# One attention-and-experts block on one core: masks, casts, maxima and logits rearranged

**Profiler page.** How to read it: one execution, slowest core, us unless ns; L and a number is a source line. 1 busy time by engine, 2 the same in 40 slices (tenths; PEclk the granted TensorE clock), 3 DMA queues, 4 the chain that set the end, 5 groups by cost and what they waited for, 6 DMA issues and landing times. The chain is left out here.

```text
span 747.8 us, 22799 instructions
## 1 busy us (share of the span) xinstructions
PE 676.6 (90%) x9058; PEld 580.7 (78%) x9058; DVE 534.6 (71%) x1464; ACT 413.4 (55%) x864; POOL 349.4 (47%) x365
## 2 busy tenths in 40 slices
PE   7789889899999898999987888799999999999995
PEld 6557668677777686777775765499999999999994
DVE  6767658988889889888785556457776577775662
ACT  3326657666667676666674561255664565654550
POOL 5303104446344354454443341235677666776656
PEclk8858999999999999999999789889999999999998
DMA  7934995856165263571543433475666666676411
GB/s 203 248 89 125 270 213 164 238 168 181 60 178 142 88 184 95 165 196 49 151 142 113 142 127 120 137 258 167 206 208 227 209 216 219 193 242 196 132 48 45
DMA packets 99051, 122.57 MB, mean 164 GB/s; under 512 B 8973, under 2 KB 87912, under 8 KB 98962
## 3 DMA queue, kind: packets, MB, share of 16 engines
q1 hardware_dynamic: 79186, 92.88, 42.2%
q0 software_dynamic: 6656, 17.89, 6.4%
q10 hardware_dynamic: 13120, 10.55, 5.5%
HBM read 64.31 MB, written 28.45 MB: 124 GB/s over the span
## 5 line engine op out<-in xcount | busy, mean ns | idle before, releaser
L868 ACT ACTIVATE p_t<-bank 128x512 f32<-128x512 f32 x128 | 76.2, 596 | 78.3 <-PE bank L674 78.1
L1682 DVE SCALAR_TENSOR_TENSOR h_l<-bank,h_h 128x320 fp32r<-128x320 f32 x128 | 62.3, 487 | 74.1 <-ACT h_h L1643 69.6
L1255 POOL TENSOR_TENSOR parts<-rest,parts 128x512 bf16<-128x512 f32 x32 | 37.3, 1164 | 98.1 <-DVE parts L930 98.1
L1564 PE MATMUL bank<-h_h,w_h 128*128 128x320 f32 x256 | 80.5, 314 | 1.9 <-DVE h_l L1682 0.7
L1564 PE MATMUL bank<-xt_h,w_h 128*128 128x320 f32 x256 | 80.6, 315 | 1.4 <-DVE xt_l L1677 1.4
L1564 PE MATMUL bank<-xt_h,w_l 128*128 128x320 f32 x256 | 80.3, 314 | 0.0
L1564 PE MATMUL bank<-xt_l,w_h 128*128 128x320 f32 x256 | 80.2, 313 | 0.0
L1564 PE MATMUL bank<-h_l,w_h 128*128 128x320 f32 x256 | 79.1, 309 | 0.0
L1564 PE MATMUL bank<-h_h,w_l 128*128 128x320 f32 x256 | 79.1, 309 | 0.0
L1076 DVE TENSOR_REDUCE nmx<-bank 128x4 f32<-128x384 f32 x128 | 66.4, 548 | 13.9 <-PE bank L641 13.4
L832 ACT ACTIVATE bank<-mask_k 128x512 f32<-128x512 bf16 x126 | 75.6, 600 | 0.7
(11 more groups left out here) (260 smaller groups left out, 1915.0 us busy)
## 6 DMA issues: line engine op xcount, KB each, us to landing
q_stack_or_weights<-in_L_ffn_w SPq DMA_DIRECT2D x32, 1024.0 KB, 7.4
q_stack_or_weights<-parts SPq DMA_DIRECT2D x96, 128.0 KB
expert_in<-zero ACTq DMA_DIRECT2D x20, 515.0 KB
k_stack_or_last_rows<-parts SPq DMA_DIRECT2D x48, 128.0 KB, 2.4
k_stack<-parts SPq DMA_DIRECT2D x48, 128.0 KB, 2.4
residual<-expert_in SPq DMA_DIRECT2D x16, 259.0 KB
xin<-in_L_attn_x SPq DMA_DIRECT2D x8, 512.0 KB, 6.1
xg<-expert_in SPq DMA_DIRECT2D x16, 256.0 KB
```

Of the source, the lines that this page charges most:

```text
L868: nc.scalar.activation(p_t[slot % NPT][:, :], S2[slot % 2][:, :], ACT.Exp).then_inc(exp_ready.sem, 1)
L1255: g.tensor_tensor(parts[m][:, 2, :], rest[m % 2][:, :], parts[m][:, 1, :], ALU.subtract).then_inc(p3_ready.sem, 1)
L1564: last = mm(dst, l, r, start=(n == 0), stop=(n == len(terms) - 1))
L1682: v.scalar_tensor_tensor(h_l[:, m, :], UP[m % NU][:, 0:CAP], 0.0, h_h[:, m, :].bitcast(F32), ALU.max, ALU.subtract).then_inc(h_split.sem, 1)
```

**Starting point.**

| | before |
|---|---|
| time, median of 3 | 745.99 us (745.61 to 748.89) |
| time of the profiled execution | 749.56 us |
| its span | 747.8 us |
| TensorE busy | 676.6 us, 90% |
| VectorE busy | 534.6 us, 71% |
| ScalarE busy | 413.4 us, 55% |
| GpSimd busy | 349.4 us, 47% |
| granted TensorE clock, mean | 0.951 |

**Task.**

```python
# local attention: blocks of 64 queries see 128 keys
mask = base[None, :, :] & blk0
sc = jnp.einsum('bhnid,bhnjd->bhnij', Qb, Kw) / np.sqrt(D).astype(np.float32)
sc = jnp.where(mask[None, None], sc, -jnp.inf)
p = jax.nn.softmax(sc, axis=-1)
...
# latent attention: keys and values pooled over 8 tokens to 64 latents
GK = _pool_to_latents(x @ wgk)...
GV = _pool_to_latents(x @ wgv)...
...
# router
logits = tokens @ gate_w.T            # 16 experts
probs = jax.nn.softmax(logits, axis=-1)
expert_idx = jnp.argmax(probs, axis=-1)
locations = jnp.cumsum(mask, axis=0) - 1
```

**Modification.**

- `scores_q`: the score products now come first, with start on the first tile; the masks are added behind them, and for the outer thirds of each 96 keys only (4 matmuls of 256 columns where there were 4 of 384), with one further matmul of 32 columns for the first block.
- The second bf16 part of Q and K is cast by ScalarE at the end of the slot instead of by VectorE.
- VectorE takes the maxima of two heads in one instruction over banks 0 and 1; heads 4 and 5 now both go in slot 12.
- The logits: new job `D.GL` (slot 12) uses the gate, padded to 32 columns, as weights in four column groups and gives logits with experts on partitions; ScalarE copies them out; `D.LG` (now slot 13) transposes them.
- The pooled tokens are stored once, not twice; `job_GV` runs twice the matmuls, in two column groups.
- Two small VectorE additions of the router become one.
- Ahead of the expert stage 13 filler matmuls run instead of 8, and 5 more behind the first transposes.

```diff
-    12: ["C.PR0", "D.LG"],
-    13: ["C.PR1"],
+    12: ["C.PR0", "D.GL"],
+    13: ["C.PR1", "D.LG"],
...
-S1_NEXT = {10: [0, 1], 11: [2, 3], 12: [4], 13: [5], 14: [6, 7], 15: [8, "M0"], 16: [9, 10]}
+S1_NEXT = {10: [0, 1], 11: [2, 3], 12: [4, 5], 14: [6, 7], 15: [8, "M0"], 16: [9, 10]}
...
                     def job_GV(job, b, p, m):
                         r = bank(job)
                         for k in range(KD):
-                            last = mm(r[:, 0:LD], hbar[:, k, :, :], wgv_s[:, k, :], start=(k == 0), stop=(k == KD - 1))
+                            for i in range(2):
+                                last = mm(r[i * NL:(i + 1) * NL, 0:LD], hbar[:, k, :], wgv_s[:, k, :], start=(k == 0), stop=(k == KD - 1))
...
+                    def job_GL(job, b, p, j):
+
+                        r = bank(job)
+                        pe.wait_ge(h2t_ready.sem, h2t_ready.at(b, 2))
+                        for k in range(KD):
+                            for t in range(NT):
+                                last = mm(r[32 * t:32 * t + 32, 0:P], gate_t[:, k, :], d_t[:, k, t * P:(t + 1) * P],
+                                          start=(k == 0), stop=(k == KD - 1), skip_group_check=True)
+                        last.then_inc(ring_full, 1)
+
                     def job_LG(job, b, p, j):
                         r = bank(job)
-                        pe.wait_ge(h2t_ready.sem, h2t_ready.at(b, 2))
-                        for t in range(NT):
-                            for k in range(KD):
-                                last = mm(r[:, t * E:(t + 1) * E], d_t[:, k, t * P:(t + 1) * P], gate_t[:, k, :],
-                                          start=(k == 0), stop=(k == KD - 1))
-                        last.then_inc(ring_full, 1)
+                        pe.wait_ge(gl_ready.sem, gl_ready.at(b, 1))
+                        tr(r[:, 0:P], gl_s[:, :], ident[:, :]).then_inc(ring_full, 1)
...
                         r = s1_bank(b, h)
-                        for a in range(P // QB):
-                            mm(r[QB * a:QB * a + QB, 0:NT * SEEN], ident_b[:, QB * a:QB * a + QB], mask_q[:, :, :], start=True, stop=False,
-                               skip_group_check=True)
                         for w in range(S // QB):
                             t, a = divmod(w, P // QB)
-                            last = mm(r[QB * a:QB * a + QB, t * SEEN:(t + 1) * SEEN], q_st[p][0:KS_ROWS, h, w * QB:(w + 1) * QB],
-                                      k_st[p][0:KS_ROWS, h * S + w * QB:h * S + w * QB + SEEN], start=False, stop=(w == S // QB - 1),
-                                      skip_group_check=True)
+                            mm(r[QB * a:QB * a + QB, t * SEEN:(t + 1) * SEEN], q_st[p][0:KS_ROWS, h, w * QB:(w + 1) * QB],
+                               k_st[p][0:KS_ROWS, h * S + w * QB:h * S + w * QB + SEEN], start=(t == 0), stop=False,
+                               skip_group_check=True)
+
+                        def thirds(ap):
+                            return ap.rearrange("p (t c j) -> p t c j", t=NT, c=SEEN // QB)
+
+                        mm(r[0:QB, QB:2 * QB], ident_b[:, 0:QB], mask_q[:, 0, QB:2 * QB], start=False, stop=False, skip_group_check=True)
+                        for a in range(P // QB):
+                            last = mm(thirds(r[QB * a:QB * a + QB, 0:NT * SEEN])[:, :, 0:3:2, :], ident_b[:, QB * a:QB * a + QB],
+                                      thirds(mask_q[:, :, :].rearrange("p t j -> p (t j)"))[:, :, 0:3:2, :], start=False,
+                                      stop=(a == P // QB - 1), skip_group_check=True)
                         last.then_inc(s1_full.sem, 1)
...
+                    def job_GL(job, b, p, j):
+                        r = full(job)
+                        nc.scalar.activation(gl_s[:, :], r[:, 0:P], ACT.Copy).then_inc(gl_ready.sem, 1)
...
+                    def second_part(b, m):
+                        act.wait_ge(rest_ready.sem, rest_ready.at(b, m + 1))
+                        nc.scalar.activation(parts[m][:, 1, :], rest[m % 2][:, :], ACT.Copy).then_inc(p2_ready.sem, 1)
+
                     def tail(kind, s, c, slot):
+                        for m, name in enumerate(("A.Q0", "A.K0", "A.Q1", "A.K1")):
+                            if name in SLOT_JOBS[slot] and (s, name) in JOB_AT:
+                                second_part(s + 1, m)
...
                     def part_rest(job, b, m, scale):
...
-                        dve.wait_ge(rest_ready.sem, rest_ready.at(b, m + 1))
-                        v.tensor_copy(parts[m][:, 1, :], rest[m % 2][:, :]).then_inc(p2_ready.sem, 1)
...
-                        v.tensor_scalar(to[:, :, ROW_T], rows[:, :, ROW_T], float(S), None, ALU.add)
-                        v.tensor_scalar(to[:, :, ROW_G], rows[:, :, ROW_G], 4.0, None, ALU.add)
+                        v.tensor_tensor(to[:, :, ROW_T:ROW], rows[:, :, ROW_T:ROW], bc(row_step[:, :].unsqueeze(1), [P, NT, 2]), ALU.add)
...
+                    def take_two(b, h):
+
+                        n = S1_ORDER.index(h)
+                        assert n % 2 == 0 and S1_ORDER[n + 1] == h + 1
+                        dve.wait_ge(s1_full.sem, s1_full.at(b, n + 2))
+                        v.tensor_reduce(nmx[:, :, h:h + 2].rearrange("p t h -> p h t"),
+                                        pair[:, :].rearrange("p (n c) -> p n c", n=2)[:, :, 0:NT * SEEN].rearrange("p n (t j) -> p n t j", t=NT),
+                                        AX_X, ALU.max, negate=True).then_inc(s1_free.sem, 2)
...
-                    for _ in range(8):
-                        mm(YA[0][:, 0:P], ident[:, :], ident[:, :], start=True, stop=True)
+                    def keep_busy(n):
+
+                        for _ in range(n):
+                            mm(YA[0][:, 0:P], ident[:, :], ident[:, :], start=True, stop=True)
+
+                    keep_busy(13)
                     transpose_rows(0, 0, 0)
+                    keep_busy(5)
```

More of the change, by code:

```diff
@@ L156, in load_w2 @@
             sp.dma_start(w2_f[p][:, :, :], w2[e].rearrange("(m p) n -> p m n", p=P)).then_inc(w2_in[p].sem, 16)
-        ps = [top.enter_context(nc.psum_tensor(f"bank{i}", [P, 512], F32)) for i in range(8)]
+        pair = top.enter_context(nc.psum_tensor("bank0_and_1", [P, 1024], F32))
+        ps = [pair[:, 0:512], pair[:, 512:1024]] + [top.enter_context(nc.psum_tensor(f"bank{i}", [P, 512], F32)) for i in range(2, 8)]
         att = ExitStack()
@@ L196, in adaln_moe_kernel @@
             rout_s, wout_s = sb("rout_s", [P, D]), sb("wout_s", [P, KD, D])
-            gate_t = sb("gate_t", [P, KD, E])
+            gate_t = sb("gate_t", [P, KD, 32])
+            gl_s = sb("logit_rows", [P, P])
             xin = sb("xin", [P, NT, D])
@@ L263, in adaln_moe_kernel @@
             hT_h, hT_l = sb("hT_h", [P, KD, S], F32R), sb("hT_l", [P, KD, S], F32R)
-            hbar = sb("hbar", [P, KD, 2, NL])
+            hbar = sb("hbar", [P, KD, NL])
             mod_b = sb("mod_b", [P, 2, KD])
@@ L316, in adaln_moe_kernel @@
             turn = sb("turn", [1, 1])
+            row_step = sb("row_step", [P, 2])
             lg = sb("lg", [P, NT, E])
@@ L363, in adaln_moe_kernel @@
             scattered = sig("scattered", NT, 16)
+            gl_ready = sig("logit_rows_ready", 1)
             loc_ready = sig("loc_ready", 1)
@@ L366, in adaln_moe_kernel @@
             ones_set = sem("ones_rows_set")
-            blanks, N_BLANKS = sem("buffers_blanked"), 16
+            blanks, N_BLANKS = sem("buffers_blanked"), 18
             c_inn, wq_in, wk_in = sem("cond_in"), sem("wq_in"), sem("wk_in")
@@ L380, in rows_head @@
                 return w_.rearrange("p k (g r h) -> p (k g) r h", g=2, r=HD)
-            hbar_chain = sig("hbar_chain", KD)
             gate_chain, mx_chain = sig("gate_chain", 1), sig("max_chain", 8)
@@ L389, in adaln_moe_kernel @@
             read_by = {"A.GQ": (gq_ready, 1), "A.GK": (gk_ready, 1), "A.GV": (gk_ready, 2), "C.RP": (remt_ready, 1),
-                       "D.LG": (lg_ready, 1), "D.LOC": (loc_ready, 1)}
+                       "D.GL": (gl_ready, 1), "D.LG": (lg_ready, 1), "D.LOC": (loc_ready, 1)}
             for i in range(2):
@@ L531, in job_GK @@
                         for k in range(KD):
-                            last = mm(r[:, 0:NL], wgk_s[:, k, :], hbar[:, k, 0, :], start=(k == 0), stop=(k == KD - 1))
+                            last = mm(r[:, 0:NL], wgk_s[:, k, :], hbar[:, k, :], start=(k == 0), stop=(k == KD - 1))
                         last.then_inc(ring_full, 1)
@@ L759, in _ @@
                                    "R": job_R, "PR": job_PR, "RP": job_RP, "RO": job_RO, "LT": job_LT, "OT": job_OT,
-                                   "WO": job_WO, "H": job_H, "LG": job_LG, "LOC": job_LOC}, head))
+                                   "WO": job_WO, "H": job_H, "GL": job_GL, "LG": job_LG, "LOC": job_LOC}, head))
                 @block.scalar
@@ L882, in _ @@
```

(18 more changed lines are left out.)

**After the run.** Slower: a run takes 1.2% more time than it did.

The changed kernel took 755.94 us (median of 4 runs, 753.18 to 756.65) against 745.8 us before (744.99 to 748.89). The ratio is 1.0123, with a 95% interval of 1.0091 to 1.0155: the change made the kernel slower by 10.1 us. The profiled execution took 756.37 us with a span of 754.6 us; the one of before took 749.56 us, which is 3.8 us above its median. So the two traces show only 6.8 us of the difference, and the other 3.3 us can be placed in no stretch.

A forecast was written before the change was run, and what follows sets the result against it. TensorE was taken to set the pace in the attention stage: 0.7 + 1.1 + 1.2 - 0.5 = 2.5 us a step, times 7 is 17.5 us, plus about 1 us, 18.5 us in all. Forecast 728 us, between 718 and 739.

The forecast's parts named there:

- about 1 us besides: Outside the seven mid steps: about 1 us more gained for the masks of batch 0 and the clock at the expert stage's start.
- That shortens the waits for the maxima; I count 1.2 us a step: Attention mid steps: 3.4 us less VectorE work shortens TensorE's waits for the maxima, gaining 1.2 us a step.
- The saving of VectorE work: Attention mid steps: VectorE loses casts 2.3 us, paired maxima 0.7 us and small ones 0.4 us, together 3.4 us.
- The pairs' own share: VectorE in mid steps: seven pairs of maxima save about 0.1 us on each 0.55 us, 0.7 us.
- The way to the other side: Slots 2 and 3: ScalarE waits delay over 3 us a step, paired maxima free banks late; about 752 us; slower 0.03.
- a delay on ScalarE: Slots 2 and 3: ScalarE, in order, waits for VectorE's rest, delaying masks and exponentials by over 3 us a step.
- The work taken from TensorE: Attention mid steps: TensorE loses 0.7 us by the masks and 1.1 us by the logits in each step.
- the masks of a head: Score products: a third fewer mask columns, less an extra small matmul, save about 0.045 us, times 16 heads 0.7 us.
- the logits with the transpose: Logits in mid steps: eight matmuls in four column groups and a transpose take about 0.8 us, not 1.88; 1.1 us less.
- TensorE sets the pace: Attention mid steps: TensorE, busy 35.4 to 35.6 us of 38, is the bound, partly idling for VectorE's maxima.
- the full clock of the middle steps: Attention mid steps: TensorE was described at full granted clock; no term was given for a change there.
- The casts on ScalarE: Slots 2 and 3: two casts stand ahead of setting the next mask, charged with 0.5 us a step.

**Why the prediction was wrong.**

Forecast were 728 us, a gain of 18.5 us (2.5 us in each of seven steps and about 1 us besides), and a chance of 0.92 for faster. Measured were 755.94 us against 745.8, slower by 10.1 us.

**The main cause: the maxima by pairs took away the alternation of two banks.** One VectorE instruction over both score banks can start only when both are full, and frees both only at its end. Put alone into the kernel before, the pairs made it 8.4 us slower (754.23 us); taken alone out of the changed kernel, they gave 6.6 us back (749.35 us). Most of what the traces show of it lies in the prologue, where little else fills TensorE. Two heads took 1.50 us there before, 2.45 us after the change and 2.61 us with the pairs alone; in the changed kernel with the pairs undone it was 1.42 us, at the same granted clock of 0.5. In all, the stretch up to the pooling of batch 1 became 5.9 us longer with the pairs alone and 3.4 us shorter with the pairs undone. The step of the prediction that failed is "That shortens the waits for the maxima; I count 1.2 us a step": it took the pairs as VectorE work saved and paid no price for the lost overlap. The saving of VectorE work came as forecast, 3.4 us a step (210.3 us busy in five middle steps before, 193.5 after), but it shortened no wait: in these five steps TensorE waited 13.1 us for VectorE's maxima, where it had waited 9.8 us, which is 0.7 us a step more and not 1.2 us less. With the pairs undone it waited 9.8 us, as before the change, though VectorE did 2.7 us less in a step; with the old logits put back and the pairs kept it waited 8.7 us. So the longer waits in the steps need the pairs and the new logits together, and the largest saving seen with the shifted casts was 0.2 us a step. The pairs' own share was mis-sized: 0.7 us a step was forecast for seven pairs, but two single maxima overlap and take 1.01 us, one pair 0.95 us, so 0.4 us. The way to the other side that the prediction named held this mechanism ("the paired maximum frees both banks late") and a time of 752 us, but gave "slower" a chance of 0.03 only, led with a delay on ScalarE, and looked for both in the steps, not in the prologue. The Trainium skill, in "PSUM — Partial Sum Buffer", section "Summary: rules for kernel authors", says that matmuls should target a different bank than the one being read. With both score banks in one reduction none is left for them, and TensorE waits 1.15 us for each pair in the prologue.

**The work taken from TensorE was sized nearly rightly, and won nothing in a step.** Forecast was 0.045 us less for the masks of a head; from the start of one instruction to the next they take 0.12 us now, where it was 0.17 us. Forecast was 0.8 us for the logits with the transpose; the trace has 0.58 us to the next instruction and about 0.2 us. The two together were to be 1.8 us a step; 1.3 us of busy time was seen. But the step did not shrink by it. The premise "TensorE sets the pace" failed: with the pairs undone, one middle step ran at full clock, TensorE was busy 44.68 us of it where 45.98 us had been usual, and VectorE 40.53 where it was 42.66. It took 49.59 us, for 49.78. As read from that one step, the saved time is handed back in the slots from the logits to the end of the round (12 to 16 of 17): VectorE works in them with a single break of 0.21 us, on the routing chain, the maxima and the gating, and the first routing reduction does not come earlier than before, at 12.75 us against 12.31 us from the start of the step, because a ScalarE copy, a transpose and a slot lie in front of it now.

**The clock moved, and the prediction had no term for it.** It had taken the full clock of the middle steps as given. After the change the granted clock fell to 0.5 for about 3.5 us in each of the five middle steps, behind the shorter logits, where TensorE was already waiting. A step with such a dip took 0.8 to 1.6 us more than one without, on average over the steps of a trace. With the old logits alone put back, two of the five steps kept a dip, and the five took 251.1 us instead of 255.4, against 248.7 before. With five filler matmuls ahead of the new logits, two kept a dip as well, but the kernel took 758.3 us. At the end it is the other way round: from the last step to the experts it took 104.4 us with the old logits and 98.7 us with the new, and a stretch of 8 us at a granted clock of 0.57 behind the last step's logits is there in all three traces with the old logits and in none of the three with the new. With the old logits put back the kernel took 757.34 us, so as a whole they moved the time by less than can be told. That TensorE's lighter load alone sets where the clock falls is not shown: before the change it was busy 2.62 of 4 us behind the logits at full clock, after it 2.48 of 4 us ahead of a dip.

**The casts on ScalarE** were charged with 0.5 us a step. In middle steps at full clock the exponentials of two heads come 1.0 to 1.4 us later in the step than before, but the score products of the heads behind start at the same places of the step as before, within 0.25 us, and no delay of the step is seen. In the first step TensorE waited 1.36 us for ScalarE's next mask behind two casts, and from the pooling to the build of `gk_bd` that step took 16.6 to 17.2 us in all four traces with these casts, and 14.9 to 15.0 us in both without. That points to 2 us, once. It is not shown to be the casts, which were not undone by themselves: the new order of the masks and the single store of the pooled tokens sit in the same four kernels.

**What stays open.** With the pairs undone the kernel is still 3.5 us slower than before (749.35 against 745.8 us). Its trace shows the losses of the first steps and of the dips, and gains of 4.6 us before the experts and 2.4 us in them. How much of it goes to the casts, the order of the masks or the logits was not separated: no kernel without pairs had the casts or the logits put back. Why the dips vanished in some steps only, with the fillers as with the old logits, is not explained either. Each kernel was traced once; the whole 8.4 and 6.6 us of the pairs are shown by the medians, and the traces place 5.9 and 3.4 us of them in the prologue.

**What to carry to other kernels.**

Merging two instructions that read two banks in turn saves little (0.06 us here) and can cost the overlap of producer and consumer (about 1 us a pair): look for the stretch in which nothing else fills the gap, often the prologue. Work taken off the busiest engine is worth nothing in a stretch that another engine's chain sets, and small shifts of TensorE's work can move where the granted clock falls, which took back more than was saved in the middle steps here and gave some at the end. So before a gain is counted, ask which wait ends last in just these slots, and read the granted clock in windows of a few microseconds there.

**What the runs showed of the hardware.**

Two VectorE maxima in a row, each with a length of 0.55 us, took 1.01 us together, and one over twice the data 0.95 us: the fixed part that a merged instruction saves is smaller than the single length suggests.

The granted clock was periodic with the kernel's own steps: a dip of 3 to 5 us, worth 1.7 us of clock, came once in each middle step, although TensorE was busy for 229.5 of 255.4 us. Five fillers (1.28 us busy where they were read) were followed by three middle steps without it and two with it. The kernel before, hardly busier at the same place, had none in five steps, but had one of 8 us behind the logits of its last step, which the change removed.
